# A fused attention and mixture-of-experts layer: fewer expert weights cast ahead in HBM, one more weight piece staged in SBUF, the first bias in halves

### Which function is being tuned?

```python
# per core: x is [2048, 1024] fp32
x = x + layernorm(local_attention(layernorm(x)))    # 16 heads, windows of 512 with the window before
x = x + layernorm(ffn(layernorm(x)))

def ffn(x):                                         # E = 8 experts, top 2, inner width 2048
    t = x * rsqrt(mean(x * x) + eps) * norm_scale
    logits = t @ gate_w + gate_b
    w = softmax of the two largest logits, zero for the other experts
    for w1, b1, w2, b2, we in experts:              # w1 [1024, 4096], w2 [2048, 1024]
        h = t @ w1 + b1
        g, l = min(h[..., ::2], 7), clip(h[..., 1::2], -7, 7)
        acc += we * ((g * sigmoid(1.702 * g) * (l + 1)) @ w2 + b2)
    return x + acc
```

### What does the change do?

The casts ahead leave out the first expert and one of the two down pieces of each other expert: 7 casts of 4096 KB for `wub` and 7 of 2048 KB for `wdb` (piece 1 of the down weights) stand where 8 and 8 of 4096 KB stood. The first expert's pieces are loaded from fp32 with a cast on the way. Piece 0 of the down weights becomes a staged piece like `wupc`: it is loaded from fp32 at the place of the index list that loads `wupc` piece 0, and VectorE copies it in every block at unit 3; the copy of `wupc` piece 1 moves to unit 0 of the next block. The up bias has one buffer instead of two and is loaded in two halves of 1024 KB, behind the `wupa` loads instead of ahead of them. The order of GpSimd's issues in a block is changed accordingly, and some index arithmetic in the routing.

```diff
@@ GpSimd, during attention
-        for i in range(E):
+        for i in range(1, E):
             r0 = i * NP * 128
-            e.dma_start(out=wub_d[r0:r0 + NP * 128, :], in_=wua_d[r0:r0 + NP * 128, :],
+            e.dma_start(out=wub_d[r0 - NP * 128:r0, :], in_=wua_d[r0:r0 + NP * 128, :],
                         max_dma_last_dim=8192).then_inc(wbf_st[i], 16)
             if i < E - 1:
-                e.dma_start(out=wdb_d[r0:r0 + NP * 128, :], in_=wdn_d[r0:r0 + NP * 128, :],
+                e.dma_start(out=wdb_d[r0 // NP - 128:r0 // NP, :], in_=wdn_d[r0 + 128:r0 + NP * 128, :],
                             max_dma_last_dim=8192).then_inc(wbf_st[i], 16)
...
             elif what == "early" and a[0] == 0:
-                e.wait_ge(wbf_st[0], 32)
                 e.wait_ge(kp_mm, C * KC)
                 for u in range(NP):
-                    e.dma_start(out=wupa[u][:, :], in_=wub_d[u * 128:(u + 1) * 128, :]).then_inc(up_in[u], 16)
+                    e.dma_start(out=wupa[u][:, :], in_=wua_d[u * 128:(u + 1) * 128, :],
+                                max_dma_last_dim=8192).then_inc(up_in[u], 16)
                 e.wait_ge(v_mm, C * KC)
                 for j in range(NP):
-                    e.dma_start(out=wdn[j][:, :], in_=wdb_d[j * 128:(j + 1) * 128, :]).then_inc(dn_in[j], 16)
+                    e.dma_start(out=wdn[j][:, :], in_=wdn_d[j * 128:(j + 1) * 128, :],
+                                max_dma_last_dim=8192).then_inc(dn_in[j], 16)
...
@@ GpSimd, in the blocks
+        def stage_down(t):
+            fetch(wall[:, 6 * UW:7 * UW], wdn_d, sti[:, NP * t:NP * t + 1], w_most, sd_in)
+
+        def bias(t, h):
+            fetch(b1bc[:, h * 2048:(h + 1) * 2048], b1_d, b1i[:, 2 * t + h:2 * t + h + 1], b1_most, b1_in[h])
...
         for j in range(NP):
             stage(0, j)
+        stage_down(0)
         for b in range(NB):
...
             if nb < NB:
+                e.wait_ge(up_mm, b * U + 1)
+                fetch(wupa[0][:, :], wub_d, dni[:, NP * nb:NP * nb + 1], wb_most, up_in[0])
                 if b >= 1:
-                    e.wait_ge(l_ok, b * U)
-                fetch(b1bc[nb % 2][:, :], b1_d, b1i[:, nb:nb + 1], b_most, b1_in[nb % 2])
-                e.wait_ge(up_mm, b * U + 1)
-                fetch(wupa[0][:, :], wub_d, dni[:, NP * nb:NP * nb + 1], w_most, up_in[0])
+                    e.wait_ge(c1_ok, b)
+                    stage(b, 1)
             if b >= 1:
                 e.wait_ge(dn_mm, b * U)
-                fetch(wdn[1][:, :], wdb_d, dni[:, NP * b + 1:NP * b + 2], w_most, dn_in[1])
+                fetch(wdn[1][:, :], wdb_d, d1i[:, b:b + 1], d1_most, dn_in[1])
             if nb < NB:
                 e.wait_ge(up_mm, b * U + 2)
-                fetch(wupa[1][:, :], wub_d, dni[:, NP * nb + 1:NP * nb + 2], w_most, up_in[1])
+                fetch(wupa[1][:, :], wub_d, dni[:, NP * nb + 1:NP * nb + 2], wb_most, up_in[1])
+                e.wait_ge(l_ok, b * U + 2)
+                bias(nb, 0)
...
             if nb < NB:
-                e.wait_ge(dn_mm, b * U + 2)
-                fetch(wdn[0][:, :], wdb_d, dni[:, NP * nb:NP * nb + 1], w_most, dn_in[0])
+                e.wait_ge(l_ok, nb * U)
+                bias(nb, 1)
                 if nb + 1 < NB:
-                    for j in range(NP):
-                        e.wait_ge(cp_ok, NP * b + j + 1)
-                        stage(nb, j)
+                    e.wait_ge(c0_ok, nb)
+                    stage(nb, 0)
+                    e.wait_ge(cd_ok, nb)
+                    stage_down(nb)
...
@@ VectorE, in the blocks
-                away = new * (NP * UW)
-            if u >= 2 and b + 1 < NB:
-                dve_home(e, b + 1, u - NP, away)
+                away, far = new * (NP * UW), new * (6 * UW)
+                dve_home(e, b + 1, 0, away)
             if u == 3 and b + 1 < NB:
+                dve_down_home(e, b + 1, far)
+            if u == 0 and b >= 1:
+                dve_home(e, b, 1, away)
...
+    def dve_down_home(e, t, away):
+        e.wait_ge(sd_in, 16 * t)
+        e.wait_ge(dn_mm, U * t - 2)
+        e.drain()
+        e.tensor_copy(wall[:, 0:UW], wall[:, ds(away, UW)]).then_inc(cd_ok, 1)
```

More of the change, by code:

```diff
@@ L279, in build_nc @@
     wdn_d = nc.dram_tensor("wdn", [E * NP * 128, 2 * DW], F32, kind="ExternalInput")
-    b1_d = nc.dram_tensor("b1", [E, U * 1024], F32, kind="ExternalInput")
+    b1_d = nc.dram_tensor("b1", [2 * E, U * 512], F32, kind="ExternalInput")
     b2_d = nc.dram_tensor("b2", [E, D], F32, kind="ExternalInput")
     y_d = nc.dram_tensor("y", [S, D], F32, kind="ExternalOutput")
-    wub_d = nc.dram_tensor("wub", [E * NP * 128, UW], BF16)
-    wdb_d = nc.dram_tensor("wdb", [E * NP * 128, 2 * DW], BF16)
+    wub_d = nc.dram_tensor("wub", [(E - 1) * NP * 128, UW], BF16)
+    wdb_d = nc.dram_tensor("wdb", [(E - 1) * 128, 2 * DW], BF16)
     t2_d = nc.dram_tensor("t2", [S, D], BF16)
@@ L318, in build_nc @@
     iota_ok, const_ok = sem("iota_ok"), sem("const_ok")
-    x1_st, xn_st, wbf_st = [sem("x10_st"), sem("x11_st")], [sem("xn0_st"), sem("xn1_st")], [sem(f"wbf{i}_st") for i in range(E)]
+    x1_st, xn_st, wbf_st = [sem("x10_st"), sem("x11_st")], [sem("xn0_st"), sem("xn1_st")], [None] + [sem(f"wbf{i}_st") for i in range(1, E)]
     lnvar, lninv, t1_ok, t1T_mm, t1f_ok = sem("lnvar"), sem("lninv"), sem("t1_ok"), sem("t1T_mm"), sem("t1f_ok")
@@ L382, in build_nc @@
     dn0 = base + NP * 2 * UW
-    wdn = [at(f"wdn{j}", [128, 2 * DW], BF16, dn0 + j * 4 * DW) for j in range(NP)]
+    wall = at("wall", [128, 7 * UW], BF16, dn0)
+    wdn = [wall[:, j * UW:(j + 1) * UW] for j in range(NP)]
     home = dn0 + NP * 4 * DW
-    wupc = at("wupc", [128, 2 * NP * UW], BF16, home)
+    wupc = wall[:, NP * UW:3 * NP * UW]
     spare = home + NP * 2 * UW
@@ L1021, in build_nc @@
     o = spare + NP * 2 * UW
-    b1bc = [at(f"b1bc{i}", [128, U * 1024], F32, o + i * 4096 * U) for i in range(2)]
-    o += 2 * 4096 * U
+    assert o == dn0 + 12 * UW
+    o += 2 * UW
+    b1bc = at("b1bc", [128, U * 1024], F32, o)
+    o += 4096 * U
     b2bc = at("b2bc", [128, D], F32, o)
@@ L1042, in build_nc @@
     ohr = at("ohr", [128, 2 * NT * 128], BF16, spare)
-    rhs = at("rhs", [128, 2 * NT * 6 * NB], BF16, spare + 32768 + 16384)
-    x1_at = [spare + i * 4096 for i in range(8)] + [spare + 32768 + 16384 + i * 4096 for i in range(4)] + \
+    rhs = at("rhs", [128, 2 * NT * 6 * NB], BF16, spare + 32768)
+    x1_at = [spare + i * 4096 for i in range(8)] + [spare + 32768 + i * 4096 for i in range(4)] + \
         [base + i * 4096 for i in range(4)]
@@ L1059, in build_nc @@
     for n, w in (("lg", NT * E), ("oh1", NT * E), ("oh2", NT * E), ("ky", NT * E), ("ky2", NT * E), ("mx", NT), ("kx", NT),
-                 ("mx2", NT), ("kx2", NT), ("dd", NT), ("pp", NT * E), ("sk2", NB), ("chg", 40), ("cvs", NB * NP), ("pf", 2 * NT), ("bf", 2 * NT), ("rf", 2 * NT), ("ne", E),
+                 ("mx2", NT), ("kx2", NT), ("dd", NT), ("pp", NT * E), ("chg", 40), ("cvs", NB * NP), ("pf", 2 * NT), ("bf", 2 * NT), ("rf", 2 * NT), ("ne", E),
                  ("nkm", E * E), ("nbk", E), ("incl", E), ("bas", E), ("tot", 1), ("bm", NB), ("bc8", NB * E), ("pq", NB * E),
@@ L1065, in build_nc @@
     nk8 = keep("nk8", E * NTH, F32)
-    dnf, b1f = keep("dnf", NB * NP, F32), keep("b1f", NB, F32)
+    dnf, b1f = keep("dnf", NB * NP, F32), keep("b1f", 2 * NB, F32)
     whi, wmi, wlo = keep("whi", 2 * NT, BF16), keep("wmi", 2 * NT, BF16), keep("wlo", 2 * NT, BF16)
@@ L1073, in build_nc @@
     o = scr_end
-    dni, sti, mski, b1i, b2i = keep("dni", NB * NP, I32), keep("sti", NB * NP, I32), keep("mski", 2, I32), keep("b1i", NB, I32), keep("b2i", NB, I32)
+    dni, sti, d1i, mski, b1i, b2i = keep("dni", NB * NP, I32), keep("sti", NB * NP, I32), keep("d1i", NB, I32), keep("mski", 2, I32), keep("b1i", 2 * NB, I32), keep("b2i", NB, I32)
     gidx, sidx, wsl = keep("gidx", NB, I32), keep("sidx", NB, I32), keep("wsl", NB, F32)
@@ L1084, in build_nc @@
     b1_in, b2_in = [sem("b10_in"), sem("b11_in")], sem("b2_in")
-    st_in, cp_ok, nxt_ok = [sem(f"st{j}_in") for j in range(NP)], sem("cp_ok"), sem("nxt_ok")
+    st_in, c0_ok, c1_ok, nxt_ok = [sem(f"st{j}_in") for j in range(NP)], sem("c0_ok"), sem("c1_ok"), sem("nxt_ok")
+    sd_in, cd_ok = sem("sd_in"), sem("cd_ok")
     xtm_in = [sem(f"xtm{i}_in") for i in range(2)]
@@ L1112, in sp_moe @@
             if tt == 0:
-                e.wait_ge(cp_ok, NP * (NB - 1))
+                e.wait_ge(c0_ok, NB - 1)
+                e.wait_ge(c1_ok, NB - 1)
             elif tt == 8:
-                e.wait_ge(l_ok, (NB - 1) * U)
+                e.wait_ge(cd_ok, NB - 1)
             elif tt == 12:
@@ L1127, in pool_moe @@
     def pool_moe(e):
-        w_most, b_most = e.to_reg(E * NP * 128 - 1), e.to_reg(E - 1)
+        w_most, wb_most, d1_most, b1_most, b2_most = e.to_reg(E * NP * 128 - 1), e.to_reg((E - 1) * NP * 128 - 1), e.to_reg((E - 1) * 128 - 1), e.to_reg(2 * E - 1), e.to_reg(E - 1)
```

(73 more changed lines are left out.)

### What does the profiler show before the change?

One profiled execution on the slowest core, in us unless ns is written; L12 is line 12 of the kernel. 1 busy time (PEld: TensorE's weight loads), 2 busy tenths in 40 slices (PEclk: granted clock), 3 DMA queues, 4 the chain that ended last, 5 costly groups with the idle time before them and its releaser, 6 DMA issues.

```text
span 1902.5 us, 29096 instructions; the slowest of 8 cores (1872.0 to 1902.5 us)
## 1 busy us (share of the span) xinstructions
PE 1475.2 (78%) x8168; PEld 744.0 (39%) x8168; DVE 1186.3 (62%) x1990; ACT 733.7 (39%) x1351; POOL 626.2 (33%) x521
## 2 busy tenths in 40 slices
PE   3777999999998632008988999899877999999910
PEld 1333455555554322003444444344433444444400
DVE  5657888888788235004656666556455666667647
ACT  1454777777777531002322223222212232233323
POOL 3000000010002000002555565356444566656425
PEclk9999999999999855558999999899989999999965
DMA  9999999999999999994449437987989884652485
GB/s 187 147 125 130 114 155 149 146 147 142 142 143 146 152 157 147 147 247 117 71 75 299 79 62 221 206 289 140 236 187 328 216 238 78 197 153 34 99 278 199
DMA packets 98391, 310.21 MB, mean 163 GB/s; under 512 B 40704, under 2 KB 46848, under 8 KB 90304
## 3 DMA queue, kind: packets, MB, share of 16 engines
q0 software_dynamic: 78352, 244.73, 71.0%
q1 hardware_dynamic: 18864, 63.48, 10.6%
q10 hardware_dynamic: 1024, 0.13, 0.1%
HBM read 951.88 MB, written 116.92 MB: 562 GB/s over the span
## 4 chain that ended last, share of the span: by engine, by line
PE 30%; DMA 15%; another core or an unknown queue 6%; POOL 3%; issue 3%; DVEq 3%; DVE 2%; ACT 1%; POOLq 0%; SPq 0%; ACTq 0%
PE psU L1254 19%; DMA wupa<-wub,dni 10%; PE psY L1275 9%; DMA wdn<-wdb,dni 2%; DVEq L1538 2%; PE psV L1264 1%; POOL wdn L1131 1%; DMA wupc<-wuc,sti 1%; PE psV L1234 1%; DMA b2bc<-b,b2i 1%; DMA zin<-zt 0%; POOL wupc L1131 0%; POOL zt L1142 0%; DVE fst L1537 0%
## 5 line engine op out<-in xcount | busy, mean ns | idle before, releaser
L1254 PE MATMUL psU<-wupa,xfm 128*128 128x512 bf16 x1248 | 301.6, 398 | 62.4 <-DMA wupa<-wub,dni 60.9
L1511 DVE TENSOR_TENSOR gt<-psU,b1bc 128x512 f32<-128x512 f32 x156 | 107.6, 690 | 365.6 <-PE psU L1254 326.3
L1290 ACT ACTIVATE gt<-gt 128x512 f32<-128x512 f32 x156 | 98.2, 630 | 555.2 <-DVE gt L1511 534.4
L588 DVE TENSOR_REDUCE mxv<-psS 128x1 f32<-128x512 f32 (+1 forms) x448 | 248.9, 572 | 84.9 <-PE psS L932 50.9
L1275 PE MATMUL psY<-wdn,hf 128*128 128x512 bf16 x1248 | 295.4, 380 | 6.3 <-ACT hf L1296 3.2
L1254 PE MATMUL psU<-wupc,xfm 128*128 128x512 bf16 x1248 | 282.1, 379 | 0.0
L783 ACT ACTIVATE attnT<-psTT 128x512 bf16<-128x512 f32 x448 | 220.8, 506 | 136.5 <-PE psTT L958 92.3
L1555 DVE COPY wupc<-wupc 128x8192 bf16 x76 | 174.3, 2294 | 54.8 <-DMA wupc<-wuc,sti 28.2
L1254 PEld LDWEIGHTS psU<-wupa,xfm 128*128 128x128 bf16 x1248 | 123.2, 102 | 209.2 <-issue 91.4
L1131 POOL DMA_INDIRECT wdn<-wdb,dni x76 | 149.0, 1960 | 122.7 <-PE psY L1275 96.3
L863 PE MATMUL psPP<-t1fm,wqk 128*128 128x512 bf16 x512 | 181.5, 392 | 2.7 <-DVE t1fm L572 2.1
(11 more groups left out here) (270 smaller groups left out, 2159.0 us busy)
## 6 DMA issues: line engine op xcount, KB each, us to landing
wub<-wua POOLq DMA_DIRECT2D x8, 4096.0 KB, 409.1
wdb<-wdn POOLq DMA_DIRECT2D x8, 4096.0 KB, 457.1
xln<-x SPq DMA_DIRECT2D x18, 512.0 KB, 14.5
zt<-xln SPq DMA_DIRECT2D x16, 512.0 KB, 19.7
x1b<-x SPq DMA_DIRECT2D x16, 512.0 KB, 13.8
zin<-zt SPq DMA_DIRECT2D x16, 512.0 KB, 13.7
y<-x1b SPq DMA_DIRECT2D x16, 512.0 KB, 2.7
xre<-x SPq DMA_DIRECT2D x14, 512.0 KB, 21.6
```

The source lines that it names most:

```text
L588: e.tensor_reduce(mxv[:, m:m + 1], psS[:, b0:b0 + w], AX.X, OP.max).then_inc(mx_ok, 1)
L1254: mm = e.matmul(psU[n % 2][:, g * 512:(g + 1) * 512], xfm[b % 2][:, kc * B:(kc + 1) * B], w[:, w0 + kc * 1024 + g * 512:w0 + kc * 1024 + ( ...
L1511: e.tensor_tensor(g[:, :], ps[:, 0:512], b1bc[b % 2][:, u * 1024:u * 1024 + 512], OP.add).then_inc(g_ok, 1)
```

### How fast was the old version?

| | |
|---|---|
| time, median of 3 runs | 1900.14 us (1880.43 to 1902.5) |
| profiled execution: its own time | 1904.07 us |
| its span (slowest core, core 5) | 1902.5 us; cores 1872.0 to 1902.5 us |
| mean granted TensorE clock | 0.904 on core 5, 0.904 to 0.910 over the cores |
| busy: PE, DVE, ACT, POOL | 1475.2 (78%), 1186.3 (62%), 733.7 (39%), 626.2 (33%) us |
| matmul up from `wupa`, x1248 | 398 ns mean; from `wupc` 379 ns |
| DVE copy of a `wupc` piece (L1555), x76 | 174.3 us, 2294 ns each |
| DVE adds of one unit (L1511, L1512), clamp and product (L1519) | 690, 680 and 693 ns; the clamp 0.43 us |
| software DMA queue of GpSimd | 244.73 MB, 71.0% of 16 engines' span |
| first expert matmul, last expert matmul | starts at 865.1 us and about 1800 us |

### What did the forecast say?

It took PE's wait for the first tokens, behind GpSimd's queue, and the changes of expert as what matters: 1900 - 100 (start) - 30 (changes of expert) + 20 (staged pair) + 5 (copies) = 1795 us, 8 in 10 between 1755 and 1840.

### Faster or slower?

Change in run time: -3.8%.

The changed kernel takes 1846.69 us (median of 4 runs, 1816.87 to 1966.3); the kernel before, measured beside it, 1893.79 us (1880.43 to 1902.5). The ratio is 0.9623, 95% interval 0.9505 to 0.9741: faster by 3.8%.

What follows compares the result with a forecast made beforehand.

Steps and rivals of the forecast that it cites:

- The start: Before the first block: GpSimd's queue empties about 129 us earlier, more than PE's 107 us wait; blocks start about 100 us earlier.
- The loads from fp32: First expert's 8.4 MB in GpSimd's queue: at about 149 instead of up to 279 GB/s, 26 us more.
- the end of the routing: Before the blocks: routing done at about 756 us; the blocks then start once the gather has landed.
- The changes of expert: PE's 60.9 us wait for `wupa`: less bias ahead and one down piece fewer in the burst give back 30 us.
- The staged pair: Two staged pieces loaded one behind the other: VectorE waits 3 us more for each of seven experts, 20 us.
- its rival: Staged pairs hold VectorE, and through it PE, some 10 us each: 70 us; third copy 39 us; total about 1910 us.
- The copies: VectorE in every block: a third copy of 2.29 us just fits into its unit; 5 us counted for slips.

### Why the kernel became faster, and by less than forecast

The main cause: the casts ahead of the first loads in GpSimd's queue shrank from 67.1 to 44.0 MB, and the expert blocks, which had to wait for the end of that queue, start 129 us earlier (863.3 to 734.2 us, mean of the cores). With only the 14.7 MB of the staged down pieces cast ahead again and no longer staged, the start came 65 us later (799.0 us): 47 us in PE's wait for the first tokens, 18 us in a later end of the routing. With all the left-out casts made again, into tables that nothing reads, the start went back to 876.2 us and the time to 1961.67 us, while the blocks took the same 969.0 us; of these 142 us, 46 are the wait for the tokens and 96 a later routing, mostly because GpSimd stood about 110 us at the issue of its last cast and held up attention (PE waited 75.2 us behind it on core 5), so that this run does not price the bytes by itself. Of the 129 us, the blocks give back 40 (928.9 to 969.0 us), and the mean span falls by 91 us (1889.8 to 1799.2 us).

The start. The prediction took the 107 us that PE waits for the first tokens as queue, reckoned the queue 129 us shorter, and so counted about 100 us. The mechanism was right: the wait fell from 107.9 to 7.1 us. The working was not. The 149 GB/s by which the left-out casts were priced at 155 us is the rate of all queues together; the casts by themselves ran at 82 to 83 GB/s (67.1 MB by 805.1 us, 44.0 MB by 535.2 us on core 5), and the last one landed 270 us earlier. Much of that lay idle, since the places of the first expert's weights came free only at 595.6 us. The loads from fp32 were counted at 26 us more; where they came right behind the casts, the last one landed 83 to 84 us after the last cast, against 50 us from bf16. In the changed kernel the last of these loads landed at 699.7 us instead of 855.0, 155 us earlier and ahead of the end of the routing, so that the routing now sets the start. That the start moved by 129 us, the very number reckoned for the queue, is chance.

The prediction took the end of the routing as fixed; here a term is missing. It came at 727.1 instead of 755.4 us, 28 us earlier. Of these, 6 us were won by the time the first expert's loads were issued: in the kernel before GpSimd had stood 36 us at the issue of its last cast, and the kernels without such a stand issued these loads at 589 to 590 us, the one before at 596.0 (means of the cores). The other 22 us lie between that issue and the end of the routing (159.4 us before, 136.9 in the changed kernel; with both down pieces cast ahead 155.1, with all casts put back 154.1). SyncE's transfers landed sooner there; the last two groups on core 5, before and after (size, then median us from issue to landing):

```profile
t<-t2t SPq DMA_DIRECT2D x4, 256.0 KB, 39.4
x<-xln SPq DMA_DIRECT2D x2, 512.0 KB, 46.4
```

```profile
t<-t2t SPq DMA_DIRECT2D x4, 256.0 KB, 17.3
x<-xln SPq DMA_DIRECT2D x2, 512.0 KB, 23.9
```

With both down pieces cast ahead they took 33.2 and 40.1 us. The Trainium skill says in "DMA: Bandwidth & Descriptors", section "Queues, rings and completion order", that each DMA engine serves the queues it has work for in turn. The trace agrees: from 540 to 595 us, when GpSimd's queue had next to nothing left in the changed kernel (the engines' share from 540 to 580 us was 0.13, before it was 1.01), a 512 KB store (`zt` from `xln`) landed in 2.6 us instead of 14.7. From 620 to 700 us the engines were full in both kernels (shares of 1.01 to 1.03), and what shared them with SyncE was casts from HBM to HBM before and loads into SBUF after. That the transfers account for all of the 22 us, and why they land sooner beside loads than beside casts, is not shown.

The changes of expert. The prediction gave back 30 us, half of PE's wait for `wupa`. In an expert's last block that wait did fall, from 21.2 to 2.5 us a core, but VectorE now waits 23.7 us there for the bias, which has moved behind it. The load that was taken from the head of the queue is needed a few microseconds later itself. All blocks other than those of the staging, the third copy included, together gained 7 us, where 25 had been forecast. With the bias loads skipped altogether the blocks took 10 us less, little more than the 7 us by which the mean spans of two runs of the changed kernel differ.

The staged pair. This is the step that failed most: 20 us were counted, 48 measured (the excess of the staging blocks over a block without loads went from 39.7 to 87.4 us a core). The prediction looked at VectorE alone, which needs the second piece 5.4 us after the first, and its rival too, which priced the pair at 70 us, went through VectorE. VectorE does wait for the down piece (38.6 us a core). But the next `wupa` load stands behind both pieces, PE waits for its signal even where the load is skipped, and that wait grew from 21.9 to 72.3 us a core in these blocks; the signal of one such empty load came 20.87 us after its issue, while 4.09 MB, most of it the pair, went through. With the down piece loaded at three quarters of an expert's blocks instead, the excess of these blocks fell from 88.8 to 25.2 us (cores 2 to 7), though 30 us of it came back at the change of expert. With the down piece not staged at all the blocks took 896.3 instead of 971.3 us.

The kernel without that staging also shows what it was worth on the whole: its 14.7 MB of casts, put back, delayed the start by 65 us. Staging the down piece saves 65 us before the blocks and costs 75 within them. The time with it and without it cannot be told apart (ratios to before 0.9623 and 0.9555, with intervals that overlap). What remains as the gain is the rest of the change: the first expert's 8.4 MB no longer cast ahead (start at 799.0 instead of 863.3 us), and blocks of 896.3 instead of 927.9 us. These 32 us come with the new order of lists, the later copy of the second `wupc` piece and the single bias buffer together; which of them brings how much was not tested.

The copies. A third copy on VectorE in each block was counted at 5 us. Blocks without any load went from 0.2 us below 22.1 us to 0.4 us above it, on some 12 such blocks a core: about 7 us. Nearly all of the rise lies on cores 6 and 7 (1.0 and 1.9 us above), and with the same copies these two show no more than 0.3 us where the casts were put back or the bias was skipped. So the copy fits into its unit, as forecast.

The sum. The forecast was 1795 us, 105 less than before, with 1755 to 1840; the runs took 1816.87 and 1825.61 us, some 72 less than the 1893.79 us of the kernel before beside them. By the terms, as means of the cores, the start gave 129 us instead of 100, the staged pair took 48 instead of 20, and all other blocks gave 7 instead of 25: 88 us instead of 105, with the mean spans 91 us apart. (The profiled execution of the kernel before was at the upper end of its runs, and that of the changed kernel the shorter of two; so the spans differ by more than the runs.) The direction and the main cause held. The size was nearly right in part by luck, as the 29 us more at the start and the 28 us more for the staged pair cancel.

### What carries over to other kernels?

A transfer that a kernel skips still has a place in its queue, and whoever waits for its signal waits for everything ahead of it: when two large loads are put into one step, look for the next signal behind them, not only for the user of the two. Bytes taken from a queue ahead of a stage are worth their time at most until something else ends last, and moving them into the stage itself has a price there: take both from the stage they act in. A rate read off all queues together is not that of one of them: see how many bytes of the one in question landed by when. A load moved from the head of a burst to its end needs a look at when it is needed itself.

### What was not expected of the hardware?

GpSimd's issue of a cast can stand for long when many have been given out: 104.7 us on core 5 for the last of 23, 36 us for the last of 16 in the kernel before, 0.5 us for the last of 14 in the changed one, and everything behind it on GpSimd stands too (PE lost 75.2 us by it where it stood 104.7). A load that moves nothing signals only behind the loads ahead of it in its queue (20.87 us after its issue). All queues together moved 200 to 218 GB/s while the first expert's fp32 weights went into SBUF with a cast on the way, and about 150 GB/s while casts went from HBM to HBM, both beside attention's own traffic; SyncE's transfers landed in about half the time beside the first.
